# Key projections of the masked cross-attention spread tile by tile through the quantised layer

### Which function is being tuned?

```python
def bit_linear(x, w):
    xq = act_quant(x)          # per token: round(x * 127 / max|x|), then back
    wq = weight_quant(w)       # round(w / mean|w|) clipped to -1..1, times mean|w|
    return einsum('bsd,hd->bsh', xq, wq)
h = bit_linear(x, w1)                              # 128 -> 512
h = silu(depthwise_conv1d(h, conv_w, conv_b))      # 3 taps over 32 steps
return bit_linear(h, w2)                           # 512 -> 128
```

```python
qh = split_heads(q @ w_q + b_q)
kh = split_heads(ctx_1024 @ w_k + b_k)             # the key projections
vh = split_heads(ctx_1024 @ w_v + b_v)
scores = where(mask, NEG, einsum('bhqd,bhkd->bhqk', qh, kh) / sqrt(D_K))
```

### What was edited?

Five key tiles stay in front (K_FIRST). One tile follows in each of the four rounds in which TensorE makes the dequantisation rows and transposes, and seven follow between pairs of the sixteen first matmuls; on ScalarE they stand at the answering places. The key matmuls now use banks 5 and 7, and the rows and transposes have one bank each (4 and 6) in place of two, so a round waits for the ScalarE copies of the round before ahead of its first matmul. The values of the last context row come at the end.

```diff
+        K_FIRST = 5
+        k_bank = (bank[5], bank[7])
+
-        def keys_pe(pe):
-            pe.wait_ge(sem("b_yz"), 2)
-            for t in range(NT):
+        def keys_pe(pe, tiles):
+            for t in tiles:
                 pe.wait_ge(sem(f"in{t % 2}"), X_IN + 16 * (t // 2 + 1))
                 for u in range(3):
                     i = 3 * t + u
                     if i >= 2:
                         pe.wait_ge(sem("k_s"), i - 1)
-                    pe.matmul(bank[4 + i % 2][:, 0:KU], w("xk"), k_ctx[t % 2][:, u * KU:(u + 1) * KU],
+                    pe.matmul(k_bank[i % 2][:, 0:KU], w("xk"), k_ctx[t % 2][:, u * KU:(u + 1) * KU],
                               start=True, stop=True).then_inc(sem("k_p"), 1)
...
         def c_pe(pe):
-            keys_pe(pe)
+            pe.wait_ge(sem("b_yz"), 2)
+            keys_pe(pe, range(K_FIRST))
             pe.wait_ge(sem("dve_once"), ONCE["c_wsum"])
             pe.matmul(bank[0][:, 0:2], c_ones, c_wsum, start=True, stop=True).then_inc(sem("pe_once"), 1)
             pe.wait_ge(sem("dve_once"), ONCE["c_identb"])
             for c in range(NC):
                 pe.wait_ge(sem("c_scale"), c + 1)
+                if c >= 1:
+                    pe.wait_ge(sem("c_R"), c)
+                    pe.wait_ge(sem("c_qT"), c)
                 for t in range(4):
-                    ins = pe.matmul(bank[4 + c % 2][:, t * P:(t + 1) * P],
+                    ins = pe.matmul(bank[4][:, t * P:(t + 1) * P],
...
                 ins.then_inc(sem("c_qt"), 1)
-                if c >= 1:
-                    pe.wait_ge(sem("c_R"), c)
-                    pe.wait_ge(sem("c_qT"), c)
+                keys_pe(pe, [K_FIRST + c])
             pe.wait_ge(sem("c_wq"), 2)
             for k in range(16):
...
                 pe.matmul(bank[k % 4], c_w1q[:, j * P:(j + 1) * P], c_qT[:, c * CH:(c + 1) * CH],
                           start=True, stop=True).then_inc(sem("c_h"), 1)
+                if k % 2 and k > 1:
+                    keys_pe(pe, [K_FIRST + NC + k // 2 - 1])
+            last_values_pe(pe)
...
         def c_act(act):
-            keys_act(act)
+            keys_act(act, range(K_FIRST))
             for c in range(NC):
...
                    .then_inc(sem("c_qT"), 1)
+                keys_act(act, [K_FIRST + c])
...
             for j in range(4):
+                if j >= 1:
+                    keys_act(act, [K_FIRST + NC + 2 * j - 1])
                 if j >= 2:
                     silu(j - 2)
                     act.wait_ge(sem("c_hs"), j - 1)
                 act.wait_ge(sem("c_hp"), 4 * j + 4)
                 act.activation(steps(c_t[j % 2]), c_hp[j % 2][:, :, 1:S + 1], ACT.Identity,
                                scale=vec("convw", 3 * j + 1), bias=vec("convb", j)).then_inc(sem("c_mid"), 1)
+                keys_act(act, [K_FIRST + NC + 2 * j])
+            last_values_act(act)
             silu(2)
             silu(3)
```

More of the change, by code:

```diff
@@ L535, in keys_pe, with last_values_pe, keys_act @@
                         pe.wait_ge(sem("k_s"), i - 1)
-                    pe.matmul(bank[4 + i % 2][:, 0:KU], w("xk"), k_ctx[t % 2][:, u * KU:(u + 1) * KU],
+                    pe.matmul(k_bank[i % 2][:, 0:KU], w("xk"), k_ctx[t % 2][:, u * KU:(u + 1) * KU],
                               start=True, stop=True).then_inc(sem("k_p"), 1)
+        def last_values_pe(pe):
             pe.wait_ge(sem("once_load"), 2 * 16)
-            pe.matmul(bank[6][0:B, 0:D], k_lT, w("xv"), start=True, stop=True).then_inc(sem("k_p"), 1)
+            pe.wait_ge(sem("k_s"), K_UNITS - 1)
+            pe.matmul(k_bank[0][0:B, 0:D], k_lT, w("xv"), start=True, stop=True).then_inc(sem("k_p"), 1)
             pe.wait_ge(sem("k_s"), K_UNITS + 4)
-        def keys_act(act):
-            for t in range(NT):
+        def keys_act(act, tiles):
+            for t in tiles:
                 for u in range(3):
@@ L548, in keys_act, with last_values_act @@
                         act.wait_ge(sem(f"k_w{t % 2}"), 4 * 16 * (t // 2))
-                    act.activation(k_st[t % 2][:, u * KU:(u + 1) * KU], bank[4 + i % 2][:, 0:KU], ACT.Identity,
+                    act.activation(k_st[t % 2][:, u * KU:(u + 1) * KU], k_bank[i % 2][:, 0:KU], ACT.Identity,
                                    bias=vec("xbk")).then_inc(sem("k_s"), 1)
+        def last_values_act(act):
             act.wait_ge(sem("k_p"), K_UNITS + 1)
@@ L553, in keys_act @@
             for c in range(4):
-                act.activation(k_vl[:, c, 32 * c:32 * c + 32], bank[6][0:B, 32 * c:32 * c + 32], ACT.Copy)\
+                act.activation(k_vl[:, c, 32 * c:32 * c + 32], k_bank[0][0:B, 32 * c:32 * c + 32], ACT.Copy)\
                    .then_inc(sem("k_s"), 1)
@@ L897, in c_pe @@
                 for t in range(4):
-                    ins = pe.transpose(bank[6 + c % 2][:, t * 64:(t + 1) * 64].bitcast(BF16), c_q[:, 4 * c + t, :],
+                    ins = pe.transpose(bank[6][:, t * 64:(t + 1) * 64].bitcast(BF16), c_q[:, 4 * c + t, :],
                                        c_identb)
                 ins.then_inc(sem("c_qt"), 1)
-                if c >= 1:
-                    pe.wait_ge(sem("c_R"), c)
-                    pe.wait_ge(sem("c_qT"), c)
+                keys_pe(pe, [K_FIRST + c])
             pe.wait_ge(sem("c_wq"), 2)
@@ L947, in c_act @@
         def c_act(act):
-            keys_act(act)
+            keys_act(act, range(K_FIRST))
             for c in range(NC):
                 act.wait_ge(sem("c_Rp"), c + 1)
-                act.activation(c_R[:, c * CH:(c + 1) * CH], bank[4 + c % 2], ACT.Copy).then_inc(sem("c_R"), 1)
+                act.activation(c_R[:, c * CH:(c + 1) * CH], bank[4], ACT.Copy).then_inc(sem("c_R"), 1)
                 act.wait_ge(sem("c_qt"), c + 1)
-                act.activation(c_qT[:, c * CH:(c + 1) * CH], bank[6 + c % 2][:, 0:CH // 2].bitcast(BF16), ACT.Copy)\
+                act.activation(c_qT[:, c * CH:(c + 1) * CH], bank[6][:, 0:CH // 2].bitcast(BF16), ACT.Copy)\
                    .then_inc(sem("c_qT"), 1)
+                keys_act(act, [K_FIRST + c])
             def silu(j):
```

### Where does the old version spend its time?

One profiled execution on the slowest core, in us unless ns is written; L12 is line 12 of the kernel. 1 busy time (PEld: TensorE's weight loads), 2 busy tenths in 40 slices (PEclk: granted clock), 3 DMA queues, 4 the chain that ended last, 5 costly groups with the idle time before them and its releaser, 6 DMA issues.

```text
span 1089.7 us, 18098 instructions
## 1 busy us (share of the span) xinstructions
PE 794.7 (73%) x6131; PEld 492.1 (45%) x6131; DVE 683.8 (63%) x1409; ACT 448.4 (41%) x1018; POOL 397.2 (36%) x412
## 2 busy tenths in 40 slices
PE   4976687776632548999999999848998766424776
PEld 3653232332320435666656566622332356324776
DVE  3355999984079676777777677663434698931332
ACT  3757665623325445555555555312324322210111
POOL 3015466640010026666666666410000132234543
PEclk8998699998866668999999999869988856756998
DMA  9634930018840001333333233100001300015873
GB/s 264 230 102 112 204 93 1 0 28 253 253 115 0 1 1 45 88 88 88 90 86 94 81 96 92 33 0 0 20 10 29 78 2 4 1 44 211 278 252 109
DMA packets 65519, 97.35 MB, mean 89 GB/s; under 512 B 8682, under 2 KB 48748, under 8 KB 65216
## 3 DMA queue, kind: packets, MB, share of 16 engines
q1 hardware_dynamic: 60656, 75.47, 25.8%
q0 software_dynamic: 4816, 21.26, 5.7%
HBM read 72.41 MB, written 24.75 MB: 89 GB/s over the span
## 4 chain that ended last, share of the span: by engine, by line
PE 41%; DVE 17%; DMA 6%; issue 6%; ACT 4%; POOL 2%; SPq 1%; ACTq 0%; DVEq 0%; POOLq 0%
PE psum L1382 6%; PE psum L1107 6%; PE psum L1117 5%; PE psum L1129 3%; DMA arena<-sorted 3%; DMA keys<-ring 3%; PE psum L1740 3%; PE psum L1092 3%; PE psum L1131 2%; DVE arena L1607 2%; DVE arena L840 2%; PE psum L1402 2%; DVE ln_st L208 1%; PE psum L1750 1%; POOL sorted L1689 1%
## 5 line engine op out<-in xcount | busy, mean ns | idle before, releaser
L1181 ACT ACTIVATE arena<-psum,arena 128x257 f32<-128x257 f32 x256 | 119.1, 471 | 129.1 <-DVE arena L1219 129.1
L1055 POOL TENSOR_TENSOR arena<-arena 128x514 f32<-128x514 f32 x128 | 133.4, 1043 | 99.8 <-DVE arena L1226 98.8
L225 POOL TENSOR_TENSOR ln_rstd<-ln_var,neg_half 128x4 f32<-128x4 f32 x32 | 32.5, 1015 | 258.2 <-DVE ln_var L213 258.2
L1230 DVE COPY arena<-psum 128x512 f32<-128x512 f32 x128 | 87.6, 685 | 28.6 <-PE psum L1117 28.6
L1219 DVE TENSOR_REDUCE arena<-psum 128x2 f32<-128x514 f32 x128 | 88.3, 690 | 14.7 <-PE psum L1107 8.2
L577 POOL TENSOR_TENSOR arena<-arena 128x1024 f32<-128x1024 f32 x32 | 75.4, 2359 | 56.3 <-DVE arena L746 35.2
L1107 PE MATMUL psum<-ring,arena 64*128 64x257 f32 x512 | 92.6, 440 | 3.5 <-POOL arena L1047 2.7
L1117 PE MATMUL psum<-constants,arena 128*128 128x128 f32 x512 | 82.5, 285 | 12.9 <-DVE arena L1230 12.1
L1369 POOL TENSOR_TENSOR arena<-arena 128x1024 f32<-128x1024 f32 (+3 forms) x16 | 19.4, 1210 | 183.2 <-DVE arena L1613 183.2
L1117 PEld LDWEIGHTS psum<-constants,arena 128*128 128x128 f32 x512 | 58.8, 145 | 37.3 <-DVE arena L1230 17.7
L746 DVE TENSOR_TENSOR_SCAN arena<-arena,psum 128x1024 f32<-128x1024 f32 x32 | 73.1, 2286 | 2.8
(11 more groups left out here) (284 smaller groups left out, 1711.1 us busy)
## 6 DMA issues: line engine op xcount, KB each, us to landing
ring<-keys SPq DMA_DIRECT2D x64, 258.0 KB
arena<-in_ctxT SPq DMA_DIRECT2D x16, 516.0 KB
keys<-ring SPq DMA_DIRECT2D x16, 516.0 KB, 12.6
ring<-in_ctxT SPq DMA_DIRECT2D x16, 516.0 KB, 4.7
keys<-ring SPq DMA_DIRECT2D x64, 129.0 KB, 4.3
ring<-in_ctxT SPq DMA_DIRECT2D x64, 129.0 KB
sorted<-blank SPq DMA_DIRECT2D x1, 2967.0 KB, 12.6
arena<-sorted SPq DMA_DIRECT2D x23, 129.0 KB, 3.1
```

Of the source, the lines that this page charges most:

```text
L1055: pool.tensor_tensor(d_p[j % 2][:, cs, 0:K2], d_p[j % 2][:, cs, 0:K2], d_rs[j % 2][:, cs].unsqueeze(2).broadcast_to([P, 2, K2]), ALU.mult)\
L1181: ins = act.activation(d_p[j % 2][:, c, 0:K2], bank[c][:, 0:K2], ACT.Exp, bias=d_nmax[j % 2][:, c:c + 1], accum_out=d_sum[j % 2][:, c:c + 1])
L1230: dve.tensor_copy(d_pT[j % 2][:, 2 * half:2 * half + 2], bank[4 + half].rearrange("p (c k n) -> p c k n", c=2, k=KB)).then_inc(sem("d_pT"), 1)
```

### How long did it take before?

| | before |
|---|---|
| time, median of 3 runs (lowest to highest) | 1083.63 us (1082.26 to 1088.26) |
| the profiled execution: its time, its span | 1091.47 us, 1089.7 us |
| PE busy | 794.7 us (73%) |
| DVE busy | 683.8 us (63%) |
| ACT busy | 448.4 us (41%) |
| POOL busy | 397.2 us (36%) |
| DMA | 97.35 MB, mean 89 GB/s |

### Faster or slower?

Change in run time: -2.8%.

| | before | changed |
|---|---|---|
| time, median (lowest to highest), 4 runs each | 1084.99 us (1082.26 to 1088.26) | 1056.0 us (1052.35 to 1059.04) |
| the profiled execution's span | 1089.7 us | 1054.9 us |
| DVE busy | 683.8 us (63%) | 684.3 us (65%) |
| ACT busy | 448.4 us (41%) | 447.7 us (42%) |
| DMA | 97.35 MB, mean 89 GB/s | 97.35 MB, mean 92 GB/s |

The ratio is 0.9715, with a 95% interval of 0.9672 to 0.9759: 29 us by the medians and 31 by the ratio, inside the forecast range of 1043 to 1061 us and 6 us above its likeliest value.

The account below looks back on a forecast made before the run. VectorE's 47.95 us wait for the weight sum bounds the layer's front, stores the key block. Starting about 47 us earlier, less some 12 us lost, gives 35; less 2 us for clock, it predicts 1050 us, range 1043 to 1061.

Parts of the forecast that it names:

- about 47 us earlier: In front of the quantised layer: with five tiles ahead, the weight-sum matmul goes at about 257.5 us, so the layer starts earlier.
- the start of the later stages to follow the end of the last tap one for one: Behind the last convolution: later stages keep their length, so its end 35 us earlier carries through, before 2 us for clock.
- Its way to the other side: Interleaved waits serialise wholly, 46.3 us of tiles cancel the start gained: about 1087 us. Within 0.5%: 0.03; slower: 0.01.
- some 12 us of the 47: Loss from spread tiles: 4 us ahead of the loop and 7 to 8 in it; last convolution ends near 323.5 us.
- 2 us more for a low clock: Key matmuls in the layer's thin stage meet a lower TensorE clock: 2 us more taken off the gain.
- 4 us, from tiles paced by their stores: Ahead of the loop: nine tiles paced by stores, first matmuls near 286 us where undisturbed they come at 282.3 us.
- 7 to 8 us: Loss in the second loop: two tiles a round, 8.4 us against VectorE's about 7.3; about 9 us a round taken.
- named this in half a sentence: In the loop: both engines run in program order, so waits of one chain stop the other; about 9 us a round.

### Why was the prediction right in its result and short by 6 us?

The gain is VectorE's earlier start. In front of the quantised layer VectorE had stood idle for 47.95 us behind sixteen key tiles, because the two-column weight sum that it needs came behind them on TensorE. The prediction read this from VectorE's timeline and said that with five tiles in front it would go on about 47 us earlier; it went on 47.6 us earlier, and the last convolution tap ended 30.7 us earlier. Two runs show that this is the cause. With that one matmul moved up and no tile interleaved, the kernel was already about 25 us faster than before by its ratio (0.9771), the larger part of the changed kernel's 31 by the same measure (29 by the medians). With nine tiles in front in place of five and none in the rounds of rows and transposes, VectorE went on 16.1 us later and the kernel was about 16 us slower than the changed one. TensorE's clock in the layer is not the main cause of the gain: the run with the matmul moved alone gained most of it with a granted clock of 0.65 in the layer's loop, where the kernel before had 0.63 and the changed one 0.85.

The prediction took the start of the later stages to follow the end of the last tap one for one. That held to within the spread of single executions: 30.7 us in the trace, 29 in the medians. Its way to the other side, in which the tiles' 46 us stand wholly in the layer's chain, did not come about: with the eleven spread tiles left out altogether the last tap ended 14.6 us earlier, so they cost 1.3 us each there, where a tile in the block cost 4.21.

The step that failed is the size and the make-up of the loss: "some 12 us of the 47", with 2 us more for a low clock, 14 in all. It was 16.9 us. That explains some 3 of the 6 us by which the forecast was too low. The rest is the spread of the executions: the kernel before came out at 1084.99 us, 1.4 us above the median that the forecast started from, and the medians give 29 us where the traces give 30.7.

- Ahead of the loop (in which TensorE makes the sixteen first matmuls and VectorE takes their products and taps) the prediction had 4 us, from tiles paced by their stores. Measured were 6.6, and stores were the smaller part: with the stores cut to a sixteenth of their bytes 1.5 us of it went. With the four tiles taken out of the rounds of rows and transposes 4.2 us went. The 2.4 us that stayed were in no term of the sum. Of these, 1.4 us are the wait that the single banks bring at the low clock: the diff gives the rows and the transposes one bank each in place of two, so a round waits for ScalarE's copies of the one before (0.84 us on TensorE in each round behind the first) and takes 3.31 us, where VectorE feeds one every 2.8 us. The Trainium skill, Perfetto Trace Analysis, section "Matmuls", asks for independent matmul groups to rotate through PSUM banks so that the evacuation of one overlaps the next group; the 0.84 us in each round agree with it. The other 1.0 us is the last round at a granted clock of 0.50, in which eight records of a row matmul took 2.05 us where the kernel before, its clock risen by then, took 1.13. The changed kernel itself does not show that wait of 0.84 us: a key tile stands between its rounds, and its row matmuls behind the first round wait for nothing. So the 2.4 us are what appears once the tiles are gone, and not a part that can be taken out of the 6.6.
- In the loop the prediction had 7 to 8 us: two tiles a round at a store pace of 4.2 us are 8.4 us against VectorE's own 7.3, and it took 9. Measured were 10.3, which contain what the low clock cost, so the sum with its 2 us for the clock was near; but that was luck, as the store pace was not what ended the waits. With the stores cut to a sixteenth of their bytes the loop took 40.7 us, not less than 39.3 (at a lower clock in part of it, 0.77 in place of 1.00 from 295 to 300 us), and VectorE's longest idle time in it was 3.92 us in place of 3.71. What ended the waits is the order of the lists: a tile's third matmul waits for ScalarE, ScalarE's copy stands behind a tap or a Silu that waits for VectorE, and the layer's next matmuls stand behind the tile. The prediction had named this in half a sentence and had given it no more than the 0.6 us a round between 8.4 and 9. With the copies moved ahead of the tap alone the loop took 37.2 us, and the stores became the wait; with the copies moved and the stores cut it took 33.45 us.
- The 2 us taken off for a low clock were right in sign and about right in size. Within the loop the granted clock was 1.00 up to 308 us and 0.61 in the next 5 us, in which TensorE stood waiting for ScalarE for 3.98 us; two records of a key matmul then take 1.51 us in place of 0.84. By the rows behind that wait it comes to some 1.8 us, which is an estimate (5.43 us for records that take 3.66 at the full clock).

The Trainium skill, PSUM — Partial Sum Buffer, section "Engine vs sequencer instructions", says that ScalarE's and VectorE's queues are strictly first in, first out, and that matmuls start and complete in program order. The rows of the changed kernel agree: the layer's two ready matmuls stood until 294.37 us behind one key matmul. The Trainium skill, Perfetto Trace Analysis, section "Optimization Strategy", says that regimes with different busiest engines may gain from being interleaved. Here the trace agrees in part: by the ratios about 25 of 31 us came from letting VectorE start beside the key block, for which one matmul moved up is enough, and the rest from the interleaving proper. The split is rough, as the two ratios, 0.9771 (0.9731 to 0.9812) and 0.9715 (0.9672 to 0.9759), overlap; in the traces it is 21 us and 10 (the trace of the kernel with the matmul moved alone is of its slowest execution, 1073.82 us against a median of 1064.06).

What stays open is how much of the last 5.8 us of the loop is order, how much store pace and how much clock, since the run with the copies moved and the stores cut also kept TensorE at its full clock to 313 us; and whether the single banks cost anything in the changed kernel, whose rounds have a tile in them. Neither was tried by itself. The intervals of the changed kernel and of the kernels with small stores, with the copies moved and with both overlap (ratios 0.9715, 0.9739, 0.9699 and 0.9667), so the reading that two causes hide each other rests on one trace of each.

### What carries over to other kernels?

Look for the engine with the long idle time and the smallest thing that it waits for: one two-column matmul moved up in a list was worth most of what a rearrangement of sixteen tiles brought. When a second chain is laid into a first one's lists, price it by its hand-offs as well as by its bandwidth: for each of its steps ask which engine's list it stands in, and what that list waits for just ahead of it. When two causes bind in turn, taking away either one shows little (here minus 2.1 us in the loop for the order and plus 1.4 for the stores, the latter at a lower clock) and taking away both shows 5.8; an experiment that removes one only does not clear it.

### What did the runs show of the hardware?

TensorE's granted clock (1.00 is the level of 2.4 GHz, 0.50 that of 1.2) fell within the interleaved loop, in a stretch with a tile under way: 1.00 from 286 to 308 us, 0.61 from 308 to 313 and 0.70 from 313 to 318, in and behind a wait of 3.98 us. A chain that hands a small tile back and forth can so pay twice, once in the wait and once in slower matmuls behind it. In the rounds of rows and transposes it was 0.50 up to 323 us and 0.96 from 323 to 330 in the kernel before, whose first two rounds followed each other with 0.27 us of waiting between them, and 0.50 throughout with single banks and no tiles, where each round waited 0.84 us. The load of the Silu table took 1.28 us on ScalarE, and Silu began 0.02 us after it; in the kernel before it lay in idle time, in the interleaved one it stands in line with the key copies.
